# Cross-attention scores from 32-row slots with high and low part, in place of stacks rebuilt through DRAM

### Which function is being tuned?

```python
def _L0_xattn_ref(q, k, v, wq, bq, wk, bk, wv, bv):
    qh, kh, vh = split_heads(q @ wq + bq), split_heads(k @ wk + bk), split_heads(v @ wv + bv)
    scores = jnp.einsum('bhqd,bhkd->bhqk', qh, kh) * scale
    probs = jax.nn.softmax(scores, axis=-1)
    out = jnp.einsum('bhqk,bhkd->bhqd', probs, vh)
    return out.transpose(0, 2, 1, 3).reshape(B, -1, EMBED)
...
x = x + _L0_xattn_ref(_layernorm(x), ctx, ctx, wq, bq, wk, bk, wv, bv)
x = x + _L0_ffn_ref(_layernorm(x), ...)
```

### Which lines change?

The projections are made with every head's 16 columns twice, so that a head fills a slot of 32 rows and four heads fill 128. For k, ScalarE stores the value rounded to fp32r (khi) and VectorE what is left (klo). For q, one instruction each leaves the rounded value in the upper 16 rows of a slot and the rest in the lower 16 (qs). A score is then two matmuls over 32 rows, khi and klo against qs, as row tiles of four heads in turn, and the maximum is added as a third tile of 32 rows. The transfers through DRAM, the three bf16 parts and their instructions are gone. GpSimd spreads the maxima over eight column blocks before their transpose. The factor 1/4 moves from q into the exponential. The schedule is remade by groups of four heads, with four banks for the exponential's scores, three in the ring and one for the values, and the loop is entered with one sequence prepared; the loads of the next x and context are issued one sequence at a time.

```diff
     sel = np.zeros((P, XH, P), np.float32)
     for h in range(XH):
-        sel[h, h] = sel[32 + h, h] = 1.0
-    return {"c_rot": rot, "c_mask": mask, "c_sel": sel, "c_ident": np.eye(P, dtype=np.float32)}
+        slot = VW * (h % 4)
+        sel[slot + h, h] = sel[slot + XD + h, h] = 1.0
+    low = (np.arange(P)[:, None] % VW >= XD).astype(np.float32)
...
+        other, ahead = (1, 0) if b == 0 else (0, 1)
+        return [("lead", b, 0, 0), ("kq", other, ahead, 0), ("exp", b, 0, 0), ("heads", b, 0, 0), ("max", other, ahead, 0),
+                ("kq", other, ahead, 1), ("ln", b, 1, 0), ("exp", b, 0, 1), ("heads", b, 0, 1), ("max", other, ahead, 1),
+                ("exp", b, 0, 2), ("heads", b, 0, 2), ("max", other, ahead, 2), ("norm", b, 1, 0),
+                ("exp", b, 0, 3), ("max", other, ahead, 3), ("v", other, ahead, 0), ("turn", b, 1, 0),
+                ("heads", b, 0, 3), ("mT", other, ahead, 0), ("out", b, 0, 0)]
     SCHEDULE = attention(0) + attention(1)
-    FRONT = (("ln", ()), ("turn", ()), ("kq", ()), ("parts", (0,)), ("parts", (1,)))
-    BEFORE = ([(stage, 0, 1, heads) for stage, heads in FRONT] + [("v", 0, 1, ())]
-              + [(stage, 1, 1, heads) for stage, heads in FRONT]
-              + [("max", 0, 1, tuple(range(XH))), ("v", 1, 1, ()), ("mT", 0, 1, ())])
-    LEAD = 2
-    ring, own = (0, 1, 2, 3, 4, 5), (6, 7)
+    BEFORE = [entry for entry in SCHEDULE if entry[2] == 1]
+    GROUPS = XH // 4
+    exp_ring, ring, own = (0, 1, 2, 3), (4, 5, 6), (7,)
...
-            def restack(m, b):
-                sp.wait_ge(*p3_ready.of(m, 2 * b + 2))
-                for c in range(2):
-                    sp.dma_start(dram["parts"][b, c].rearrange("s (k p) t -> p s k t", p=P),
-                                 parts[:, b, c]).then_inc(parts_out[b].sem, 16)
-                sp.wait_ge(*probs_used.of(m - 1, XH * (b + 1)))
-                sp.wait_ge(*parts_out[b].of(m, 2))
-                for c in range(2):
-                    for g, pair in enumerate(PART_PAIRS):
-                        sp.dma_start(stack[XD * g:XD * (g + 1), b, c],
-                                     dram["parts"][b, c, pair[c]].rearrange("(h r) t -> r h t", r=XD)
-                                     ).then_inc(stacks_in[b].sem, 16)
...
+                    if stage == "kq":
+                        if stages is BEFORE:
+                            pe.wait_ge(whi_ready, 2)
+                            pe.wait_ge(wlo_ready, 2)
                         pe.wait_ge(*lo_ready.of(m, 2 * b + 2))
-                        for c in stage:
-                            w = "kqv".index(c)
-                            s = 1 if c == "q" else 0
-                            wait_emptied(pe, n, (c, b), stages, last)
+                        for s, c in enumerate("kq"):
+                            wait_emptied(pe, n, (c, b, g), stages, last)
                             for half in range(2):
-                                for i, (a, z) in enumerate(((hi, whi), (hi, wlo), (lo, whi))):
+                                heads = slice(4 * (2 * g + half), 4 * (2 * g + half) + 4)
+                                for i, (at, z) in enumerate(((hi, 0), (hi, 1), (lo, 0))):
                                     for d in range(KD):
-                                        at, wt = a[:, b, s, d], z[:, w, d]
-                                        if c == "v":
-                                            fixed, moving = at[:, half * P:(half + 1) * P], wt
-                                        else:
-                                            fixed, moving = wt[:, half * P:(half + 1) * P], at
-                                        mm = pe.matmul(bank((c, b))[:, half * N:(half + 1) * N], fixed, moving,
+                                        w = wslot[z][:, s, d, heads].rearrange("p h s r -> p (h s r)")
+                                        mm = pe.matmul(bank(c, b, g)[:, half * N:(half + 1) * N], w, at[:, b, s, d],
                                                        start=(i == 0 and d == 0), stop=(i == 2 and d == KD - 1))
-                            mm.then_inc(fills((c, b)), 1)
+                            mm.then_inc(fills(c, b, g), 1)
...
                     if stage == "max":
-                        if heads[0] == 0:
-                            pe.wait_ge(*stacks_in[b].of(m, 2 * len(PART_PAIRS)))
-                        for h in heads:
-                            wait_emptied(pe, n, ("s", b, h), stages, last)
+                        pe.wait_ge(*klo_ready.of(m, GROUPS * b + g + 1))
+                        pe.wait_ge(*qs_ready.of(m, GROUPS * b + g + 1))
+                        for pair in ((0, 1), (2, 3)):
                             for t in range(T):
-                                mm = pe.matmul(bank(("s", b, h))[:, t * N:(t + 1) * N], stack[:, b, 1, h, t * P:(t + 1) * P],
-                                               stack[:, b, 0, h, :], start=True, stop=True)
-                            mm.then_inc(fills(("s", b, h)), 1)
+                                for i, ks in enumerate((khi, klo)):
+                                    for j in pair:
+                                        h, rows = 4 * g + j, slice(VW * j, VW * (j + 1))
+                                        if t == 0 and i == 0:
+                                            wait_emptied(pe, n, ("s", b, h), stages, last)
+                                        mm = pe.matmul(bank("s", b, h)[:, t * N:(t + 1) * N], qs[rows, b, g, t * P:(t + 1) * P],
+                                                       ks[rows, b, g, :], start=(i == 0), stop=(i == 1))
+                                        if t == T - 1 and i == 1:
+                                            mm.then_inc(fills("s", b, h), 1)
...
+                    def scores(g):
+                        for k in range(T):
+                            for i in range(3):
+                                for j in range(4):
+                                    h, rows = 4 * g + j, slice(VW * j, VW * (j + 1))
+                                    if k == 0 and i == 0:
+                                        wait_emptied(pe, n, ("e", b, h), stages, last)
+                                    to = bank("e", b, h)[:, k * N:(k + 1) * N]
+                                    if i < 2:
+                                        mm = pe.matmul(to, (khi, klo)[i][rows, b, g, k * P:(k + 1) * P], qs[rows, b, g, :],
+                                                       start=(i == 0), stop=False, skip_group_check=True)
+                                    else:
+                                        mm = pe.matmul(to, sel[rows, h, :], mrow[rows, b, :], start=False, stop=True,
+                                                       skip_group_check=True)
+                                        if k == T - 1:
+                                            mm.then_inc(fills("e", b, h), 1)
+                    if stage == "lead":
+                        pe.wait_ge(*mrow_ready.of(n, b + 1))
+                        scores(0)
+                    if stage == "heads":
+                        if g + 1 < GROUPS:
+                            scores(g + 1)
...
+                        act.wait_ge(*full(m, "k", b, g))
+                        for half in range(2):
+                            c = 2 * g + half
+                            act.activation(khi[:, b, c], bank("k", b, g)[:, half * N:(half + 1) * N], ACT.Identity,
+                                           bias=bias[:, 0, c:c + 1]).then_inc(khi_ready.sem, 1)
+                        act.wait_ge(*full(m, "q", b, g))
+                        for half in range(2):
+                            c = 2 * g + half
+                            act.wait_ge(*(qs_ready.of(m, c + 1) if b == 1 else qs_ready.before(m, GROUPS + c + 1)))
+                            act.activation(qlow[:, c], bank("q", b, g)[:, half * N:(half + 1) * N], ACT.Identity,
+                                           scale=low[:, 0:1], bias=low_bias[:, c:c + 1]).then_inc(qlow_ready.sem, 1)
...
+                        pool.wait_ge(*max_ready[b].of(m, XH))
+                        pool.wait_ge(*(full(m, "mT", 0) if b == 1 else full(m - 1, "mT", 1)))
+                        pool.tensor_tensor(nm8[:, :, :, :], nm[:, b].unsqueeze(2).to_broadcast([P, T, 8, XH]),
+                                           zeros[:, :].unsqueeze(1).unsqueeze(1).to_broadcast([P, T, 8, XH]),
+                                           ALU.add).then_inc(spread.sem, 1)
...
-                        for c, kind in enumerate("kq"):
-                            dve.wait_ge(*full(m, (kind, b)))
-                            for d in range(KD):
-                                done = dve.tensor_scalar(qk[:, b, c, d], bank((kind, b))[:, d * N:(d + 1) * N],
-                                                         bqk[:, c, d:d + 1], XD ** -0.5 if kind == "q" else 1.0,
-                                                         ALU.add, ALU.mult)
```

(132 more changed lines are left out.)

183 lines of the change are left out of this document (76 added, 107 removed).

### What does the profiler show before the change?

How to read it: one execution, slowest core, us unless ns; L and a number is a source line. 1 busy time by engine, 2 the same in 40 slices (tenths; PEclk the granted TensorE clock), 3 DMA queues, 4 the chain that set the end, 5 groups by cost and what they waited for, 6 DMA issues and landing times.

```text
span 1137.7 us, 20659 instructions
## 1 busy us (share of the span) xinstructions
PE 883.0 (78%) x6456; PEld 714.6 (63%) x6456; DVE 680.2 (60%) x1823; ACT 530.3 (47%) x1310; POOL 468.4 (41%) x617
## 2 busy tenths in 40 slices
PE   3468667476737898889789879867997897898888
PEld 3245455354525687679569657745785695687667
DVE  4337567275559547655854865396567549646654
ACT  2034334244444644564464365526545643744553
POOL 2001111011028446445644645554556347446534
PEclk9689889799868899789799888877997899899789
DMA  4979859989800110011001003300110010010011
GB/s 136 123 109 103 116 122 117 134 97 120 253 19 1 29 48 19 0 55 37 0 28 46 18 10 114 125 1 9 46 37 0 28 46 18 28 37 28 0 37 55
DMA packets 98792, 66.79 MB, mean 59 GB/s; under 512 B 13468, under 2 KB 97616, under 8 KB 98640
## 3 DMA queue, kind: packets, MB, share of 16 engines
q1 hardware_dynamic: 97264, 65.57, 30.1%
q10 hardware_dynamic: 1504, 0.92, 0.3%
HBM read 43.40 MB, written 18.87 MB: 55 GB/s over the span
## 4 chain that ended last, share of the span: by engine, by line
PE 22%; issue 19%; DVE 15%; POOL 12%; ACT 2%; SPq 1%; POOLq 0%; DMA 0%; DVEq 0%; ACTq 0%
PE l_ps L1109 9%; POOL l_probs L1289 8%; PE l_ps L1120 3%; DVE r_rot L1376 3%; PE l_ps L1011 3%; DVE l_ssq L1369 3%; PE l_ps L1093 2%; POOL l_rnorm L1277 2%; PE l_ps L1060 2%; DVE r_rot L1380 2%; DVE r_rot L1378 2%; PE l_ps L1046 1%; DVE l_h L1449 1%; PE l_ps L985 1%; DVE r_rot L1386 1%
## 5 line engine op out<-in xcount | busy, mean ns | idle before, releaser
L1289 POOL TENSOR_TENSOR l_probs<-l_probs,l_share 128x128 f32<-128x128 f32 (+1 forms) x256 | 121.7, 511 | 131.2 <-DVE l_share L1405 131.2
L1277 POOL TENSOR_TENSOR l_rnorm<-l_ssq,l_mhalf 128x8 f32<-128x8 f32 x64 | 129.2, 2020 | 57.7 <-DVE l_ssq L1384 54.6
L1186 ACT ACTIVATE l_probs<-l_probs,l_nm 128x128 f32<-128x128 f32 (+1 forms) x256 | 112.9, 443 | 59.1 <-DVE l_nm L1398 59.1
L1046 PE MATMUL l_ps<-r_ident,l_probs 128*128 128x128 f32 x384 | 89.1, 369 | 44.8 <-POOL l_probs L1289 44.1
L1398 DVE CUSTOM_DVE_ANT_0 l_probs<-l_ps,l_mask,l_rnorm 128x128 f32<-128x128 f32 (+1 forms) x256 | 90.3, 412 | 39.8 <-PE l_ps L1035 39.7
L1317 POOL TENSOR_TENSOR l_ulo<-l_uf,l_uhi 128x256 fp32r<-128x256 f32 x96 | 71.3, 760 | 95.4 <-ACT l_uhi L1238 95.2
L1046 PEld LDWEIGHTS l_ps<-r_ident,l_probs 128*128 128x128 f32 x384 | 55.9, 183 | 72.4 <-DVE l_nm L1398 40.9
L636 DVE TENSOR_REDUCE x_nm<-x_ps 128x2 f32<-128x512 f32 x128 | 78.3, 684 | 33.4 <-PE x_ps L410 33.2
L1466 DVE SCALAR_TENSOR_TENSOR l_uf<-l_ps,r_b,l_sq 128x256 f32<-128x256 f32 x96 | 46.0, 480 | 83.1 <-ACT l_sq L1232 83.1
L525 ACT ACTIVATE x_probs<-x_ps 128x512 f32<-128x512 f32 x128 | 69.6, 603 | 43.4 <-PE x_ps L427 43.4
L1232 ACT ACTIVATE l_sq<-l_ps,r_b 128x256 f32<-128x256 f32 x96 | 45.4, 473 | 86.8 <-PE l_ps L1109 80.1
(11 more groups left out here) (151 smaller groups left out, 2374.8 us busy)
## 6 DMA issues: line engine op xcount, KB each, us to landing
x_stack<-parts SPq DMA_DIRECT2D x128, 128.0 KB, 8.6
parts<-x_parts SPq DMA_DIRECT2D x16, 384.0 KB, 3.7
r_yn<-y SPq DMA_DIRECT2D x18, 256.0 KB, 2.8
l_x<-x SPq DMA_DIRECT2D x16, 256.0 KB, 2.9
y<-l_h SPq DMA_DIRECT2D x16, 256.0 KB, 2.1
out_dram<-l_x SPq DMA_DIRECT2D x16, 256.0 KB, 2.2
r_rot<-in_wqkv SPq DMA_DIRECT2D x4, 768.0 KB, 7.0
x_xin<-in_x SPq DMA_DIRECT2D x8, 256.0 KB, 9.4
```

Source lines behind the costliest of these rows:

```text
L1046: mm = pe.transpose(bank("pT", b, head)[:, dst * P:(dst + 1) * P], probs[:, head, src * P:(src + 1) * P], ident[:, :])
L1186: last = act.activation(probs[:, head, at], probs[:, head, at], ACT.Exp, scale=-1.0, bias=nm[:, b, head, t:t + 1], accum_out=total[:, b, h ...
L1277: pool.tensor_tensor(rnorm[:, b, t, c], ssq[:, b, t, c], mhalf[:, :], ALU.pow).then_inc(norm_ready.sem, 1)
L1289: last = pool.tensor_tensor(p, p, share[:, b, head, t:t + 1].to_broadcast([P, (t + 1) * P]), ALU.mult)
```

### How long did it take before?

| | before |
|---|---|
| profiled execution | 1139.74 us, span 1137.7 us |
| mean granted clock of TensorE | 0.876 |
| busy, whole span | PE 883.0, DVE 680.2, ACT 530.3, POOL 468.4 us |
| start of the first and the last normalised output of cross-attention (x_y) | 101.8 and 320.9 us |
| first work of the layers on the path (PE L985) | 325.07 us |
| transfers x_stack<-parts | 128 of 128 KB, median 8.6 us to landing |

### What happened to the run time?

Run time went up by 4.8%.

The changed kernel took 1194.23 us (median of four runs, 1193.47 to 1194.64) against 1139.29 us before: ratio 1.0482, 95% interval 1.0437 to 1.0528. It is 55 us slower.

The account below looks back on a forecast made before the run. The prediction took cross-attention's step as held up by transfers, with no engine full. Steps 30 us shorter over seven and a first output another 30 us earlier gave 1139 - 60 = 1079 us, range 1050 to 1108.

Parts of the forecast that it names:

- No engine is full, VectorE is nearest: Cross-attention, 80 to 290 us: no engine full, VectorE nearest, 60.7 us of it in the row maxima.
- The change takes the transfers away, 6.6 us per step: Step between sequences: waits ending on transfers, about 41 us over 6.2 sequences, 6.6 us per sequence, vanish.
- TensorE rises by some 4.5 us per sequence, half of it on the path: Cross-attention step: TensorE's work grows some 4.5 us, of which 2.3 us lengthens the step through the bank hand-over.
- 24 more projection matmuls near 5 us: Added projection matmuls per sequence on TensorE, at 0.2 us each (from 10.4 us for 48), near 5 us.
- Row tiles at 0.068 us each: Scores per sequence: 96 row tiles at the column tiles' 0.068 us, 6.5 us, in place of 8 us.
- The strongest way to the other side: Row tiles run one after another: 11 us more per sequence, about 1157 us; slower was given chance 0.02.
- VectorE changes little: Cross-attention: VectorE's load was claimed to change little; no size given.
- The first output moves from 102 to about 70 us: Start before the loop: transfers vanish and only one sequence is prepared, so the first output comes another 30 us earlier.
- the forecast 27: Step between sequences: 31.3 - 6.6 + 2.3 = 27 us, 30 us less over seven steps.

### Why was the prediction wrong?

The main cause of the 55 us is the order of ScalarE's program in the remade schedule. In each sequence the exponentials of the first two groups of heads stand behind the evictions of the next sequence's k and q (the copies of the projections out of PSUM, where TensorE leaves its results in banks). They start 4 and 8 us after their scores are ready, and TensorE, in order, waits for them before it can make the next scores in the same banks. With only these eight exponentials moved ahead of the evictions, the kernel took 1129.6 us in place of 1194.2, a ratio of 0.992 (0.9885 to 0.9955) to the kernel before; the step between sequences fell from 38.9 to 30.7 us.

The forecast of 1079 us was 115 us short. Some 83 us of that are the steps, seven of 38.9 us in place of 27, and some 34 us the first output, at 104.1 us in place of 70. The steps of the forecast, shortened, one by one:

- "No engine is full, VectorE is nearest." By busy time between 80 and 290 us TensorE was nearer, with 143.1 of 210 us against VectorE's 123.3. The change adds work to TensorE.
- "The change takes the transfers away, 6.6 us per step." The direction was right, the size too large. The kernel before without its transfers in the loop took 1105.4 us against 1138.8, and its step was 26.7 us against 31.3: 4.6 us.
- "TensorE rises by some 4.5 us per sequence, half of it on the path, since four scores must leave their banks before the next four start." This is the step that failed. The bank hand-over was seen, but it was priced as work on TensorE, 2.3 us. What it costs is set by how late ScalarE hands the banks back, and that by ScalarE's order, which the diff shows: "kq" stands ahead of "exp", and ScalarE acts on both. Moving the exponentials ahead gave 8.2 us per step. Over the six steps that prepare a next sequence this was 57.3 us: 31.5 us less of waits on the exponentials, and 22.9 us less for the same weight loads, at a granted clock of 0.83 in place of 0.75. The share of the clock by itself no run shows.
- "24 more projection matmuls near 5 us." Left out again, by summing half the features, they gave 1.1 us per step with the schedule as changed (1178.2 us), and 0.6 us with the exponentials moved (ratios to the kernel before of 0.9846 against 0.992). The waits on the exponentials stayed when they went (33.7 us in six steps, against 35.4 with all projections), and the granted clock fell from 0.76 to 0.66; how much each took back is not shown. The price was too high as well: two of these matmuls take 0.24 us at full clock (187.07 to 187.31 us in the changed kernel), so 24 are 2.9 us. The 10.4 us for 48 hold time in which neighbouring groups overlap.
- "Row tiles at 0.068 us each." They are cheaper where nothing holds them. In the kernel with the exponentials moved, the 24 tiles of a group take from 163.40 to 164.33 us, 0.039 us each, at full clock. The strongest way to the other side that was named, row tiles one after another, did not happen. The time ended on that side by another way.
- "VectorE changes little." Its work hardly changed (686.9 us busy in all, 680.2 before). It was held back, though: before, its 16 reductions of a sequence often ran in rows of ten; now they come in blocks of four, and it idles 74.8 us in 240 for their scores. Reductions over half the keys, with the schedule as changed, gave only 1.3 us per step (1188.0 us), so their length is not what holds the step. That the blocks of four cause the idleness is not shown by itself; in six steps it fell from 79.7 to 25.9 us when the exponentials were moved, with the blocks as they were.
- "The first output moves from 102 to about 70 us." It came at 104.1. That only one sequence is prepared ahead of the loop was to save 30 us. The loop's first scores start at 58.55 us, where they started at 62.95 before, and its first sequence then takes 45.6 us to its output, where it took 38.9:

```profile
62.95 0.28 PE L425 MATMUL x_ps<-x_stack 128*128 128x256 bf16 x1 [2.66 <-ACT x_sel L534]
```

```profile
58.55 0.95 PE L417 MATMUL x_ps<-x_qs,x_khi 32*128 32x256 f32 x4 [2.82 <-ACT x_sel L532]
```

The wait for a constant (x_sel) at this place is in both kernels. What is new in the changed kernel's timeline is that sixteen small bias transfers are issued by ScalarE ahead of the copies of the weights, and that VectorE's program waits for all of them, with x_bv the last to land:

```profile
2.78 3.79 ACTq L471 DMA_DIRECT2D x_bias<-in_bk  x8
...
6.61 4.46 ACTq L471 DMA_DIRECT2D x_bias<-in_bq  x8
...
15.60 0.16 DVE L577 TENSOR_TENSOR x_low_bias<-x_bias,x_low 128x4 f32<-128x4 f32 x1 [15.60 <-DMA x_bv<-in_bv]
...
20.90 0.73 DVE L602 TENSOR_SCALAR x_xn<-x_xin,x_mv,x_rstd 128x256 f32<-128x256 f32 x2 [1.11 <-POOL x_rstd L550]
```

The first normalised input starts at 20.90 us, where it started at 10.92 before. This term failed too, by 34 us, and its cause stays open in part: no run changed this start by itself. With the exponentials moved the first output came at 98.5 us, and with half of the projections left out as well at 89.0.

What stays open is why the step is 30.7 us with the exponentials moved and not the forecast 27. The trace of that kernel has TensorE waiting 20.8 us in 180 on VectorE's reductions of the maxima, which get three banks, 3.5 us per step. Neither more banks nor a finer order was tried.

### What carries over to other kernels?

Where a schedule lists stages that several engines read, read it once for each engine: a stage that is early for TensorE may put an eviction that waits on TensorE ahead of work that is ready. Look for the engine whose next instruction waits while a later one could run; here moving eight of them was worth 64.6 us, more than leaving out all the old loop's transfers (33.4 us). Price a hand-over of buffers by the time at which the other engine gives them back, and not by the work that it delays.

### What did the runs show of the hardware?

- Work left out of TensorE went with a lower granted clock: with half of the projections gone it fell from 0.76 to 0.66 between 100 and 280 us, and the step lost only 1.1 us of the 2.9 to 5.2 us that these 24 matmuls were expected to give. Over the whole kernel the four runs had 0.824 to 0.842, against 0.843 to 0.845 with all projections. With the exponentials moved the same cut took it from 0.84 to 0.82.
- Row tiles of 32 rows, four side by side, took 0.039 us each (24 of them, eight in bf16, in 0.93 us), with 256 columns, against 0.12 us for a full tile of the projections (0.24 us for two, from 187.07 to 187.31 us in the changed kernel's timeline); both at full clock. That is three times the pace, with four tiles.
- Between the values (column tiles) and the maxima (row tiles), TensorE's weight loads sit idle with nothing in the profile to release them, some 0.7 us at a time. The waits of the changed kernel, 100 to 340 us:

```profile
PEld x_ps L395 <- issue: 11.7, 17, 0.8
```

The Trainium skill, TensorEngine Tiling (Array Packing), section Tiling Modes, says that changing the tiling mode drains TensorE. These 11.7 us, about 2 us per step, agree with that at this change of mode. From row tiles to the full tiles of the projections the timeline shows no such idle time (186.0 us in the changed kernel). No run here keeps one mode throughout.
